# One decoder layer: a new order of the work in self attention and between its halves

## The diff under test

- Self attention, VectorE: `turn_p` of tile i runs in step i + 1, behind that step's mask and maximum, not at the end of step i; `residual_a`, `statistics` and `reciprocals` have new places, and statistics run three tiles ahead, not two.
- Self attention, TensorE and ScalarE: keys of tile i + 1 come right behind its queries, ahead of the weighting of tile i - 1; the transposed x goes to another bank.
- The products are spread anew over the last steps; in self attention only key groups 0 and 1 are made, and groups 2 and 3 inside the first steps of cross attention, with every `rope_keys`, which now stands behind the first statistics.
- The window is made of one subtraction, a square on ScalarE and one comparison, not of a subtraction and three operations on VectorE.
- The first tile of x is loaded first on ScalarE's queue; wqkv comes in three parts by queries, keys and values on the sync queue; TensorE begins with 16 matmuls on ones.

```diff
-    if i < NT:
+    if i < NT - 1:
         return [(i - 3, 1 - p)] if live(i - 3) else []
-    return {NT: [(NT - 3, 1 - p), (NT - 2, p)], NT + 1: [(NT - 1, p)]}.get(i, [])
+    return {NT - 1: [(NT - 4, 1 - p), (NT - 3, p)], NT: [(NT - 2, p)], NT + 1: [(NT - 1, p)]}.get(i, [])
...
-        a_t = bank[0][:, 0:E].rearrange("p (k t) -> p k t", k=KT)
+        a_t = bank[1][:, E:2 * E].rearrange("p (k t) -> p k t", k=KT)
...
-        product_turns = {NT - 1: range(0, 7), NT: (7, 8), NT + 1: (9, 10)}
-        key_turns_a, row_turns_a = {NT + 1: 0, NT + 2: 1, NT + 3: 2}, {NT + 2: 0, NT + 3: 1}
-        key_turns_b, row_turns_b = {-1: 3}, {-1: 2, 0: 3}
+        product_turns = {(NT - 1, 0): range(0, 3), (NT - 1, 1): (3, 4), (NT, 1): (5, 6)}
...
+            def load_wqkv(f):
+                eng.dma_start(wqkv[:, :, f * E:(f + 1) * E],
+                              w_qkv_t[:, f * E:(f + 1) * E].rearrange("(k p) f -> p k f", p=P)).then_inc(in_wqkv[f], 16)
+            load_wqkv(0)
+            load_wqkv(1)
             load_x(1, 1)
-            eng.dma_start(parity[:, :], parity_c).then_inc(in_masks, 16)
-            eng.dma_start(causal[:, :], causal_c).then_inc(in_masks, 16)
+            load_wqkv(2)
+            load_x(2, 0)
...
-                    spread_keys(1)
                 if live(i + 1):
                     swap_halves(i + 1)
+                if i == -1:
+                    spread_keys(1)
...
 # GpSimd, self attention
-                if live(i + 2):
-                    inverse_root(i + 2, p, a_mean, mv, ve, a_var, rstd, a_rstd)
+                if i == -2:
+                    inverse_root(0, p, a_mean, mv, ve, a_var, rstd, a_rstd)
+                if live(i + 3):
+                    inverse_root(i + 3, 1 - p, a_mean, mv, ve, a_var, rstd, a_rstd)
...
 # ScalarE
+            eng.dma_start(xall[:, 0, :], x_cols[0]).then_inc(x_in[0], 16)
             eng.dma_start(ident[:, :], ident_c).then_inc(in_ident, 16)
-            for k in range(KT):
-                eng.dma_start(wqkv[:, k, :], w_qkv_t[k * P:(k + 1) * P, :]).then_inc(in_wqkv, 16)
+            eng.dma_start(parity[:, :], parity_c).then_inc(in_masks, 16)
+            eng.dma_start(causal[:, :], causal_c).then_inc(in_masks, 16)
...
+                    keys(i + 1, 1 - p)
                 if live(i):
                     exps(i, p, L, SELF_SCALE, a_diff, a_norm, a_exp)
-                if live(i + 1):
-                    values(i + 1, 1 - p)
+                if i >= NT - 1:
+                    products_out(i, 0)
                 if live(i - 1):
                     even_heads_out(i - 1, 1 - p)
                 if live(i + 1):
-                    keys(i + 1, 1 - p)
+                    values(i + 1, 1 - p)
                 if live(i + 2):
-                    x_t(i + 2, p, a_xt_ps, a_k_ps, a_xt, a_t)
+                    x_t(i + 2, p, a_xt_ps, a_v_ps, a_xt, a_t)
                 if i == 1:
                     eng.wait_ge(in_ident, 16)
                     eng.activation(ident_b[:, :], ident[:, :], ACT.Copy).then_inc(ident_b_made, 1)
-                for n in product_turns.get(i, ()):
-                    product_out(n)
-                if i in key_turns_a:
-                    keys_out(key_turns_a[i])
-                if i in row_turns_a:
-                    key_rows_out(row_turns_a[i])
+                if i >= NT - 1:
+                    products_out(i, 1)
+                if i == NT + 1:
+                    keys_out(0)
+                    product_out(7)
+                    product_out(8)
+                    squared_window()
+                    keys_out(1)
+                    product_out(9)
+                    product_out(10)
+                    key_rows_out(0)
...
+            def squared_window():
+                eng.wait_ge(window_steps, 1)
+                eng.activation(window[:, :, :], window[:, :, :], ACT.Square).then_inc(window_steps, 1)
...
+                if i == -1:
+                    keys_out(2)
+                    key_rows_out(1)
+                if i == 0:
+                    key_rows_out(3)
...
 # TensorE
+                    keys_a(i + 1, 1 - p)
                     values_a(i + 1, 1 - p)
-                last_steps = i >= NT
+                last_steps = i >= NT - 1
                 if last_steps and live(i - 2):
                     project_a(i - 2, p)
+                if last_steps:
+                    make_products(i, 0)
                 if live(i - 1):
                     weigh_a(i - 1, 1 - p)
-                if live(i + 1):
-                    keys_a(i + 1, 1 - p)
                 if live(i - 2) and not last_steps:
                     project_a(i - 2, p)
                 if live(i + 2):
-                    need(eng, a_v, i + 2)
+                    need(eng, a_q, i + 2)
                     transpose_x(i + 2, p, a_xh, a_xt, i + 2, a_t, a_xt_ps)
-                for n in product_turns.get(i, ()):
-                    product(n)
-                if i in key_turns_a:
-                    keys(key_turns_a[i])
-                if i in row_turns_a:
-                    key_rows(row_turns_a[i])
+                if last_steps:
+                    make_products(i, 1)
+                if i == NT + 1:
+                    keys(0)
+                    product(7)
+                    product(8)
+                    keys(1)
+                    product(9)
+                    product(10)
+                    key_rows(0)
+            eng.wait_ge(fills, 1)
+            for n in range(16):
+                eng.matmul(quad[:, n % 4, 0:P], ones[:, :], ones[:, :], start=True, stop=True)
...
+                if i == -1:
+                    keys(2)
+                    key_rows(1)
                 if first:
+                    key_rows(3)
...
 # VectorE
-                if i == NT + 1:
-                    eng.wait_ge(window_steps, 1)
-                    eng.tensor_scalar(window2, window[:, :, :], 0.0, NEG, ALU.is_gt, ALU.mult).then_inc(window_steps, 1)
-                    eng.wait_ge(window_steps, 2)
-                    eng.tensor_scalar(window[:, :, :], window[:, :, :], -float(LOOKBACK), NEG, ALU.is_lt, ALU.mult).then_inc(window_steps, 1)
-                    eng.wait_ge(window_steps, 3)
-                    eng.tensor_tensor(window[:, :, :], window[:, :, :], window2, ALU.add).then_inc(window_steps, 1)
+            def window_b():
+                eng.wait_ge(window_steps, 2)
+                eng.tensor_scalar(window[:, :, :], window[:, :, :], (LOOKBACK // 2) ** 2 + 1.0, NEG, ALU.is_gt, ALU.mult).then_inc(window_steps, 1)
...
-                for t, parity_t in self_finished(i, p):
-                    residual_a(t, parity_t)
+                if i == NT - 1:
+                    residual_a(NT - 4, 1 - p)
                 if live(i):
                     mask_a(i, p)
                     row_max(i, p, L, a_masked, a_max)
-                if live(i + 2):
-                    statistics(i + 2, p, xall[:, i + 2, :], x_in[p], nth(i + 2, p), stat, mv, a_stat, a_mean, a_xh)
+                if live(i - 1):
+                    turn_p(i - 1, 1 - p)
+                if i == -2:
+                    statistics(0, p, xall[:, 0, :], x_in[p], nth(0, p), stat, mv, a_stat, a_mean, a_xh)
                 if live(i + 2):
                     standardise(i + 2, p, xall[:, i + 2, :], mv, rstd, xh, a_rstd, a_xt_ps, i + 1, a_xh)
+                for t, parity_t in self_finished(i, p):
+                    if t != NT - 4:
+                        residual_a(t, parity_t)
+                if live(i + 3):
+                    statistics(i + 3, 1 - p, xall[:, i + 3, :], x_in[1 - p], nth(i + 3, 1 - p), stat, mv, a_stat, a_mean, a_xh)
                 if live(i):
-                    row_sum(i, p, L, a_exp, a_sum, a_rec)
+                    sums(i, p, L, a_exp, a_sum)
+                if i == NT - 1:
+                    reciprocals(i, p, a_sum, a_rec)
                 if live(i - 1):
                     merge_heads(i - 1, 1 - p)
-                if live(i):
-                    turn_p(i, p)
+                if live(i) and i < NT - 1:
+                    reciprocals(i, p, a_sum, a_rec)
                 setup_a(i)
-                if i in (NT + 2, NT + 3):
-                    rope_keys(i - NT - 2)
...
+                if i in (-2, -1):
+                    rope_keys(i + 2)
+                if i == -2:
+                    window_b()
```

More of the change, by code:

```diff
@@ L177, in decoder_layer @@
         ctxo = sb("ctxo", [P, 2, HP, P])
-        window2 = ctxo[:, :, :, :].rearrange("p a h t -> p (a h) t")
         x2, x2b, h3 = late[:, 0, :, :], late[:, 1, :, :], late[:, 2, :, :]
@@ L199, in decoder_layer @@
         res = sb("res", [P, 2, E])
-        in_ident, in_wqkv, in_masks, in_wout, in_window, in_cross_w, in_ffn_w = (sem(s) for s in (
-            "in_ident", "in_wqkv", "in_masks", "in_wout", "in_window", "in_cross_w", "in_ffn_w"))
+        in_ident, in_masks, in_wout, in_window, in_cross_w, in_ffn_w = (sem(s) for s in (
```

(47 more changed lines are left out.)

## The computation

```python
x = x + self_attention(layernorm(x))         # over the 32 positions, causal, 16 heads of 16
x = x + cross_attention(layernorm(x), ctx)   # 64 keys, latent keys of 64, 16 heads, rope,
                                             # window k_ids <= seg and k_ids >= seg - 8
x = x + ternary_ffn(x)                       # rms norm, int8-like rounding, ternary weights
# cross attention: scores = (q_nope k_nope + rope(q_rope) rope(k_rope)) * scale
#                  out = softmax(where(good, scores, -1e30)) v, then W_o
```

## Baseline

| | us |
|---|---|
| median of 3 runs (402.17 to 410.82) | 402.26 |
| the profiled execution's own time | 400.58 |
| span of its profile | 398.5 |
| TensorE busy | 339.7 (85%) |
| VectorE busy | 300.5 (75%) |
| ScalarE busy | 173.8 (44%) |
| GpSimd busy | 163.5 (41%) |
| mean granted clock of TensorE | 0.966 |

### Its profile

One profiled execution on the slowest core, in us unless ns is written; L12 is line 12 of the kernel. 1 busy time (PEld: TensorE's weight loads), 2 busy tenths in 40 slices (PEclk: granted clock), 3 DMA queues, 4 the chain that ended last, 5 costly groups with the idle time before them and its releaser, 6 DMA issues.

```text
span 398.5 us, 10614 instructions
## 1 busy us (share of the span) xinstructions
PE 339.7 (85%) x4140; PEld 257.9 (65%) x4140; DVE 300.5 (75%) x587; ACT 173.8 (44%) x366; POOL 163.5 (41%) x214
## 2 busy tenths in 40 slices
PE   0778888898978959869999999999999999998570
PEld 0766676777757538647877777777678777775440
DVE  1267676767663655897999999999999999998723
ACT  1333434343433542444564465447445644654311
POOL 1233434343435010146464636554464646264203
PEclk9999999999998986999999999999999999999966
DMA  6680433111100122403230232033113302220000
GB/s 177 193 331 14 136 105 103 36 47 39 41 17 28 54 66 66 95 15 79 67 79 9 75 79 62 19 81 80 36 47 79 79 9 60 67 67 15 4 10 26
DMA packets 18656, 26.84 MB, mean 67 GB/s; under 512 B 5232, under 2 KB 14256, under 8 KB 18480
## 3 DMA queue, kind: packets, MB, share of 16 engines
q1 hardware_dynamic: 18176, 25.32, 23.1%
q10 hardware_dynamic: 432, 0.85, 0.8%
HBM read 12.53 MB, written 4.19 MB: 42 GB/s over the span
## 4 chain that ended last, share of the span: by engine, by line
PE 50%; DVE 19%; issue 13%; POOL 11%; ACT 5%; DMA 2%; POOLq 0%; DVEq 0%; ACTq 0%
PE bank L868 14%; PE bank L807 10%; PE quad L826 6%; PE quad L858 4%; POOL pn L282 4%; POOL sd L274 4%; PE quad L836 3%; ACT st L562 3%; DVE mx L990 3%; POOL rstd L405 2%; PE bank L794 2%; DVE sm L984 2%; PE quad L844 2%; DVE sm L1059 2%; DMA xall<-x 2%
## 5 line engine op out<-in xcount | busy, mean ns | idle before, releaser
L274 POOL TENSOR_TENSOR sd<-sm,mx 128x512 f32<-128x512 f32 (+1 forms) x31 | 45.3, 1460 | 96.5 <-DVE mx L990 96.5
L282 POOL TENSOR_TENSOR pn<-pe,ri 128x512 f32<-128x512 f32 (+1 forms) x31 | 45.3, 1460 | 61.8 <-DVE ri L998 61.8
L868 PE MATMUL bank<-wvo,ctxo 128*128 128x256 f32 x256 | 63.0, 394 | 2.3 <-ACT ctxo L578 2.3
L868 PEld LDWEIGHTS bank<-wvo,ctxo 128*128 128x128 f32 x256 | 47.1, 194 | 11.1 <-ACT ctxo L578 5.1
L562 ACT ACTIVATE st<-quad 128x1024 f32<-128x1024 f32 x16 | 16.4, 1023 | 65.7 <-PE quad L826 65.7
L807 PEld LDWEIGHTS bank<-qct,wq_rope 96*128 96x128 f32 x256 | 32.7, 200 | 12.8 <-issue 11.8
L483 ACT ACTIVATE pe<-sd 128x512 f32<-128x512 f32 (+1 forms) x32 | 26.9, 842 | 31.2 <-POOL sd L274 31.1
L649 PE MATMUL bank<-xt,wqkv 128*128 128x128 f32 x256 | 37.7, 291 | 1.3 <-issue 0.9
L807 PE MATMUL bank<-qct,wq_rope 96*128 96x128 f32 x256 | 36.8, 291 | 0.4 <-ACT qct L573 0.4
L807 PE MATMUL bank<-qct,wq_latent 96*128 96x128 f32 x256 | 35.5, 284 | 0.0
L649 PEld LDWEIGHTS bank<-xt,wqkv 128*128 128x128 f32 x256 | 32.0, 195 | 4.4 <-ACT xt L471 0.9
(11 more groups left out here) (113 smaller groups left out, 644.3 us busy)
## 6 DMA issues: line engine op xcount, KB each, us to landing
q_sw<-q_sin SPq DMA_DIRECT2D x64, 128.0 KB, 2.3
xall<-x SPq DMA_DIRECT2D x16, 128.0 KB
qq<-w_o SPq DMA_DIRECT2D x1, 2048.0 KB, 10.1
x_dram<-x SPq DMA_DIRECT2D x16, 128.0 KB
xall<-x_dram SPq DMA_DIRECT2D x16, 128.0 KB, 2.4
out<-res SPq DMA_DIRECT2D x16, 128.0 KB, 2.1
kall<-kall SPq DMA_DIRECT2D x8, 128.0 KB, 2.3
wqkv<-w_qkv_t ACTq DMA_DIRECT2D x2, 384.0 KB, 6.5
```

What stands on the lines that cost most here:

```text
L274: eng.tensor_tensor(sd[:, p, 0:m].rearrange("p (h k) -> p h k", h=H), sm[:, p, 0:m].rearrange("p (h k) -> p h k", h=H), mx[:, p, :, None]. ...
L282: eng.tensor_tensor(pn[:, p, 0:m].rearrange("p (h k) -> p h k", h=H), pe[:, p, 0:m].rearrange("p (h k) -> p h k", h=H), ri[:, p, :, None]. ...
L868: last = eng.matmul(b_y, ctxo[:, p, h, :], wvo[:, h, :], start=h == 0, stop=h == HP - 1)
```

## Measured

The edit saved 3.4% of the run time.

| | before | after |
|---|---|---|
| median, us | 402.22 (401.45 to 410.82, 4 runs) | 388.63 (385.56 to 390.05, 4 runs) |
| ratio, 95% interval | 1 | 0.966 (0.958 to 0.974) |
| profiled execution, its own time | 400.58 | 390.05 |
| span of its profile | 398.5 | 386.8 |
| TensorE busy | 339.7 (85%) | 344.0 (89%) |

A forecast was written before the change was run, and what follows sets the result against it. The prediction took TensorE's work plus a small handover to bound a self-attention step; 402.3 less 11.6 (self attention), 2.5 (start) and 8.6 (between the halves) gave 379.6 us, stated as 379.5, range 373 to 387.

The forecast's parts named there:

- The side: Whole kernel: faster by over 2%, given a chance of 0.94; within 2% had 0.05 and slower 0.01.
- Self attention, forecast 11.6: Self attention: each step 0.83 us shorter over about 14 steps, 11.6 us less.
- a step of 5.9 us: Self attention: a step, before 6.73 us, lasts as long as TensorE's work plus a small handover.
- 0.83 by 14: Self attention: the gain per step in us times the approximate number of steps, 11.6 us in all.
- Change of halves, forecast 8.6: Between self and cross attention: shorter path and steadier clock, less the moved key groups' matmuls, net 8.6 us gained.
- 9 us off the path: Between the halves: with ropes, products and keys out of the way, softmax to statistics gets 9 us shorter.
- 2 for the clock: Between the halves: 2 us gained because the clock no longer falls to 0.79 and 0.70.
- 2.4 back for two moved key groups: Cross attention, ahead of its first scores: two key groups moved there cost about 2.4 us of matmuls.
- Start, forecast 2.5: Kernel start: with the first tile loaded first, 2.5 us less before TensorE must wait for weights.
- The 2.4 us that the forecast took for a tile's landing: Kernel start: later tiles land in 2.4 us, against 6.02 for the first tile beside the weights.
- After 161 us nothing changes: From about 161 us on: no gain or loss, since TensorE is busy 98.7% there.

## Looking back

### Why the forecast missed: a shorter step, and little to hide a stop behind

The forecast was 379.5 us (373 to 387), a gain of 22.7; measured were 388.63 and 13.6. The side was right, the size was not, and the time lies above the range. The two profiles differ by 11.7 us; against them the forecast is off by 7.1 us in self attention, 3.4 at the change of halves and 0.6 behind it. "Mask 0" is the start of the causal mask of the first of self attention's 16 tiles, and "first scores" those of cross attention.

**Main cause of the gain.** Two moves on VectorE carry most of it, each shown by putting it back alone. Statistics run three tiles ahead, so that standardise, and the residual, row sum and merge behind it, no longer wait for GpSimd's inverse root: with the statistics alone put back two ahead the usual step was 6.64 us, against 5.90, and the kernel took 392.16 us. And the ropes of two key groups stand behind cross attention's first statistics: put back alone, the stretch from the last mask to the first scores took 40.7 us, and the kernel 395.61 us. That stretch was 41.7 in the kernel before, 36.5 after, and 35.0 to 36.7 in all seven profiles that had this order of the ropes and no added matmuls. A third part wasn't put back alone: from the last mask until the last x1 was ready it took 10.1 us, not 14.9. TensorE had fewer products of weights ahead of its last output projection there, and 1.07 of the 14.9 us were a stop of TensorE.

**Self attention, forecast 11.6, got 4.5: the step that failed.** The forecast took a step of 5.9 us, and that is what undisturbed steps take. Its reason was wrong in part. It gave the gain to turn_p (the transpose of the normalised scores on VectorE) and to the keys' new place, and gave nothing to the earlier statistics. But with turn_p put back alone steps took 6.07 us, and in front of the late row sum VectorE had waited 1.3 us in each step for the inverse root. The keys' place wasn't tried alone.

What failed was to multiply 0.83 by 14, with nothing in the sum for late tiles and stops. At 5.90 us, the fifteen steps from mask 0 to mask 15 are 88.5; they took 98.2. Before, fifteen of 6.73 are 101.0, and they took 102.7. The excess rose from 1.7 to 9.7 us. Masks 2 to 4 have 8.4 of it (20.2 instead of 11.8), where a tile of x stood in the queue behind 3.8 MB of weights: VectorE waited 5.6 us and TensorE's clock was then halved. In the kernel before, a tile stood behind the same weights too, but came to be needed later: its mask 2 was at 30.0 us, the new kernel's at 23.7. Four later steps with stops of TensorE of 0.35 to 0.50 us were 2.7 us too long together, and the first two steps were 1.8 us under 5.90. The old step hid such stops in its 0.97 us of idle time. Timeline of the kernel before, a stop of 0.86 us in a step that still took 6.74:
```profile
65.88 1.05 PE L649 MATMUL bank<-xt,wqkv 128*128 128x128 f32 x8 [0.86 <-issue]
```
The excess is not the same each time. A second execution of the kernel after took 96.2 us for the fifteen steps, a gain of 6.5. It waited only 0.5 us for that tile (3.6 and 3.7 in two more kernels with the same loads), but TensorE stopped for 2.85 us in the step before, beside the same transfers; from mask 1 to mask 4 the two executions took 26.0 and 24.5 us, and three steps of 5.90 are 17.7. With the weights in small pieces masks 2 to 4 took 13.0 us, but the fifteen steps still 95.9 and the kernel 386.86, beside 386.59 unchanged: the lump of weights is a cause of that long stretch, but not what limits the total.

What stops TensorE is very likely the loading of instructions. In ten profiles TensorE has 35 stops of 0.3 us or more between 20 and 122 us in which it waits for nothing shown, and 34 of them ended 1.25 to 1.62 us after the end of a packet in the queue of kind instruction. That is a match in time; no kernel was run that loads less or loads earlier, and the trace doesn't say whose instructions they are. The Trainium skill, "Runtime: NRT & Kernel Launch", Instruction fetch mechanics, says that instructions come in blocks of 16 KiB through a DMA queue and that the cost is mostly hidden. The packets here are of that size (0.02 MB each), and if these are such stops, they were not hidden. That heavy transfers lengthen them isn't shown: at the same record TensorE stopped for 2.85 us with the DMA engines 93% busy and for 1.27 with them 35% busy, but in one kernel it stopped for 1.38 us with them fully busy, and in the first execution of the kernel after not at all with them 95% busy.

**Change of halves, forecast 8.6, got 5.2.** It was made of 9 us off the path, 2 for the clock, and 2.4 back for two moved key groups. Up to cross attention's first transpose, 7.4 us came, not 9 (26.37 to 18.97 from mask 15): 4.8 before the last x1 was ready and 2.6 behind it. The transpose waited 1.1 us for the last product out of ScalarE, behind the square of the window. The clock still fell: TensorE paused 1.5 us and then twice more for 0.5 and 0.4, and its granted clock was 0.66 from 130 to 140 us (0.83 in a second execution), where the kernel before had 0.79 and 0.70 over two such stretches. What it gave can't be told apart, but it wasn't the 2 us of a clock that no longer falls. On a kernel with one weight loaded later, ten matmuls with unused results in the pauses brought the first queries from 3.62 us to 2.05, and the stretch from mask 15 to the first scores from 35.1 to 33.4; the kernel's time didn't move clear of its scatter (387.47 and 386.69). Only one key group moved, as the kernel before made the last of the four inside cross attention too. It cost 3.03 us of matmuls at half clock, where one at full clock takes 1.98, and 0.46 for its rows. From the first transpose to the first scores it was 2.2 us longer than before (15.3 to 17.5), near the 2.4 of the forecast.

**Start, forecast 2.5, got 2.56, for another reason.** The first tile landed 0.35 us earlier (6.41, against 6.76), not 2.5. The 2.4 us that the forecast took for a tile's landing are those of x1's loads in the second half; the page has none for x. The Trainium skill, "DMA: Bandwidth & Descriptors", Issuing engines are not separate DMA queues, says that transfers of all issuing engines interleave on the same 16. The trace agrees, as ScalarE's queue brought the tile little sooner. The rest came from projections at full clock (2.05 us for 16 records) and one less wait before the scores. In a second profile of the same kernel those records took 3.5 us and the first mask came at 15.3, so this gain is 1.0 or 2.6, and that it met the forecast is luck.

**After 161 us nothing changes:** it held, with 0.6 us lost from the first scores to the end. TensorE was 98.7% busy from 200 to 300 us alone; from 161 to 390 us it was 92%.

### What to carry to other kernels

Look at what an in-order engine waits for in front of its critical work: a tiny result of another engine in the same step (here an inverse root of 0.55 us, waited for 1.3 us) can cost more than the work itself, and making it a tile earlier frees the chain. When a step gets shorter and fuller, don't multiply its best case by the count: transfers issued by step number now have less time to land, and stops that idle time hid come through. Judge by the excess over the ideal, stage by stage, on more than one execution.

### What the runs showed of the hardware

- TensorE stopped for up to 3.5 us within a run of matmuls that waited for nothing the trace shows; in five kernels at the same record (1.27, 1.38, 2.17, 2.85 and 3.54 us). Of 35 stops of 0.3 us or more between 20 and 122 us, 34 ended 1.25 to 1.62 us after a packet of the instruction queue.
- 16 warm-up matmuls that end at 6.5 to 7.4 us didn't always keep the clock: the 16 records from 9.3 to 9.9 us on took 2.05 us in four profiles and 3.4 to 3.7 in four others.
- A pause of 1.5 us and two of 0.4 to 0.5 were followed by a stretch at half clock, 1.2 GHz (3.79 us for 16 records); filled with ten small matmuls, the same 16 took 2.05.
